# Layer 0's rank projection in two halves of 128 columns, each with a bank and a scaling of its own

## The diff under test

`inner` runs the 4 batches of a tile as two halves of two batches, 128 columns each: 12 matmuls in place of 6, with the same weights loaded for each half, and one signal for each half. The halves go to banks 0 and 4 (even tiles) and 1 and 5 (odd tiles), where before one bank of 0 and 1 held the whole tile. VectorE scales each half in an operation of its own; what comes behind still waits for both.

```diff
+HB = BLK // 2
...
-    ps_h, ps_y, b7 = banks[0:2], banks[2:4], banks[7]
+    ps_h, ps_y, b7 = ((banks[0], banks[4]), (banks[1], banks[5])), banks[2:4], banks[7]
...
-                    dve.wait_ge(s_h, t + 1)
-                    w = wexp[:, ds(t * BLK, BLK)].unsqueeze(2).broadcast_to([P, BLK, TOK])
-                    nc.vector.tensor_tensor(hs[u].rearrange("p (b t) -> p b t", b=BLK),
-                                            ps_h[u][:, 0:BT].rearrange("p (b t) -> p b t", b=BLK), w,
-                                            ALU.mult).then_inc(s_hs, 1)
+                    for half in range(2):
+                        cols = slice(half * HB * TOK, (half + 1) * HB * TOK)
+                        dve.wait_ge(s_h, 2 * t + half + 1)
+                        w = wexp[:, ds(t * BLK + half * HB, HB)].unsqueeze(2).broadcast_to([P, HB, TOK])
+                        m = nc.vector.tensor_tensor(hs[u][:, cols].rearrange("p (b t) -> p b t", b=HB),
+                                                    ps_h[u][half][:, 0:HB * TOK].rearrange("p (b t) -> p b t", b=HB), w,
+                                                    ALU.mult)
+                    m.then_inc(s_hs, 1)
...
-                for k in range(KD):
-                    o = A_OFF + k * P
-                    m = split3(mm, by_batch(ps_h[u][:, 0:BT]), w(0, o), w(1, o), *tokens(t, k),
-                               start=k == 0, stop=k == KD - 1)
-                m.then_inc(s_h, 1)
+                for half in range(2):
+                    for k in range(KD):
+                        o = A_OFF + k * P
+                        x = [xhl[:, ds(t * BLK + half * HB, HB), h * KD + k, :] for h in range(2)]
+                        out = ps_h[u][half][:, 0:HB * TOK]
+                        m = split3(mm, out.rearrange("p (b t) -> p b t", b=HB), w(0, o), w(1, o), *x,
+                                   start=k == 0, stop=k == KD - 1)
+                    m.then_inc(s_h, 1)
```

## What the kernel has to compute

```python
def _L0_cond_ref(x, w, W_base, b_base, As, Bs):    # E = 8 experts, rank R = 16, SCALING = 2
    out = jnp.einsum('btc,oc->bto', x, W_base) + b_base
    h = jnp.einsum('btc,erc->bter', x, As)          # the rank columns: 8 * 16 = 128
    lora = jnp.einsum('bter,eor,be->bto', h, Bs, w)
    return out + lora * SCALING

x = x + _L0_cond_ref(x, cond_8, ...)
x = x + _L1_cond_ref(...)   # top-2 of 8 experts and a shared one, hidden 1024
x = x + _L2_cond_ref(...)   # top-1 of 8 experts, hidden 512
x = x + _L3_cond_ref(...)   # weights mixed by batch
```

## Baseline

| | before |
|---|---|
| measured time, median of 3 (lowest to highest) | 1297.1 us (1296.86 to 1297.7) |
| span of the profiled execution | 1296.7 us |
| TensorE matmuls, busy | 1264.9 us (98%), x11428 |
| TensorE weight loads, busy | 1250.9 us (96%), x11428 |
| VectorE | 1009.0 us (78%) |
| ScalarE | 794.6 us (61%) |
| GpSimd | 448.0 us (35%) |

### Its profile

How to read it: one execution, slowest core, us unless ns; L and a number is a source line. 1 busy time by engine, 2 the same in 40 slices (tenths; PEclk the granted TensorE clock), 3 DMA queues, 4 the chain that set the end, 5 groups by cost and what they waited for, 6 DMA issues and landing times. The chain is left out here.

```text
span 1296.7 us, 34122 instructions
## 1 busy us (share of the span) xinstructions
PE 1264.9 (98%) x11428; PEld 1250.9 (96%) x11428; DVE 1009.0 (78%) x1437; ACT 794.6 (61%) x1241; POOL 448.0 (35%) x622
## 2 busy tenths in 40 slices
PE   7999999999999999999999999999998999999898
PEld 6999999999999999999999999999998999999787
DVE  7778888777777777787777777777776898888575
ACT  3566666666665666666666666666565877777353
POOL 5434224200033223332233223332332466666222
PEclk9999999999999999999999999999999999999899
DMA  5121111100455555555555555555554355553022
GB/s 158 44 99 34 42 56 32 44 4 0 171 181 184 187 179 192 176 188 178 186 183 180 191 175 192 178 186 181 183 186 148 124 179 178 168 187 122 22 51 66
DMA packets 44428, 175.60 MB, mean 135 GB/s; under 512 B 7008, under 2 KB 15456, under 8 KB 44384
## 3 DMA queue, kind: packets, MB, share of 16 engines
q1 hardware_dynamic: 44384, 175.02, 40.3%
HBM read 166.60 MB, written 4.19 MB: 132 GB/s over the span
## 5 line engine op out<-in xcount | busy, mean ns | idle before, releaser
L601 PE MATMUL bank<-xg,whl 128*128 128x256 f32 x1568 | 443.4, 283 | 2.6 <-POOL xg L784 1.9
L602 PE MATMUL bank<-xg,whl 128*128 128x256 f32 x1568 | 441.3, 281 | 0.0
L603 PE MATMUL bank<-xg,whl 128*128 128x256 f32 x1568 | 441.0, 281 | 0.0
L942 ACT ACTIVATE whl<-raw 128x1024 fp32r<-128x1024 f32 x257 | 272.4, 1060 | 192.6 <-PE bank L603 191.4
L1017 DVE TENSOR_TENSOR whl<-raw,whl 128x1024 fp32r<-128x1024 f32 x257 | 322.3, 1254 | 86.8 <-ACT whl L942 86.1
L601 PE MATMUL bank<-ahl,whl 128*128 128x256 f32 x1072 | 303.4, 283 | 5.4 <-DVE ahl L1085 2.9
L603 PE MATMUL bank<-ahl,whl 128*128 128x256 f32 x1072 | 303.1, 283 | 0.0
L602 PE MATMUL bank<-ahl,whl 128*128 128x256 f32 x1072 | 302.5, 282 | 0.0
L601 PEld LDWEIGHTS bank<-xg,whl 128*128 128x128 f32 x1568 | 296.1, 189 | 5.0 <-issue 4.8
L602 PEld LDWEIGHTS bank<-xg,whl 128*128 128x128 f32 x1568 | 295.7, 189 | 0.0
L603 PEld LDWEIGHTS bank<-xg,whl 128*128 128x128 f32 x1568 | 295.1, 188 | 0.0
(11 more groups left out here) (129 smaller groups left out, 1694.2 us busy)
## 6 DMA issues: line engine op xcount, KB each, us to landing
raw<-in_w SPq DMA_DIRECT2D x200, 768.0 KB, 4.3
acc<-in_x SPq DMA_DIRECT2D x8, 512.0 KB, 3.6
parts<-stage SPq DMA_DIRECT2D x96, 32.0 KB, 1.8
out<-gel SPq DMA_DIRECT2D x24, 128.0 KB, 2.4
stage<-in_weight SPq DMA_DIRECT2D x8, 256.0 KB, 2.9
stage<-in_mask SPq DMA_DIRECT2D x8, 256.0 KB, 3.1
parts<-last SPq DMA_DIRECT2D x32, 32.0 KB, 1.8
out<-parts SPq DMA_DIRECT2D x8, 128.0 KB, 2.4
```

The source lines that it names most:

```text
L601: mm(out, w_lo, x_hi, start=start, stop=False, **kw)
L602: mm(out, w_hi, x_lo, start=False, stop=False, **kw)
L603: return mm(out, w_hi, x_hi, start=False, stop=stop, **kw)
L942: se.activation(whl[:, p, 0, 0:GU], raw[:, s % RAWS, 0:GU], ACT.Copy).then_inc(s_whi, 1)
```

## A guess before measuring

TensorE was taken to bound layer 0: 6 more matmuls a tile at 0.1175 us add 11.3 us over 16 tiles, about 3.5 us falls into existing waits, net about 8 us. Forecast 1305 us, range 1298.5 to 1311 us.

## Measured

The kernel needs nearly the same time, 0.34% more.

| | before | after |
|---|---|---|
| measured time, median of 6 runs each | 1297.21 us (1296.7 to 1297.7) | 1301.85 us (1301.44 to 1302.29) |
| ratio, 95% interval | | 1.0034 (1.0024 to 1.0044) |
| span of the profiled execution | 1296.7 us | 1300.5 us |
| last addition of layer 0 starts at | 63.60 us | 69.45 us |
| first low part of layer 1's activations starts at | 73.07 us | 77.40 us |

The kernel became 4.6 us slower. In the traces layer 0 ends 5.85 us later, the first step of layer 1 comes 4.33 us later, and the spans differ by 3.8 us. So two things are to be found: where 5.85 us came from, and where 1.5 us of them went on the way into layer 1.

The account below looks back on a forecast made before the run.

Parts of the forecast that it names:

- the sign: Whole kernel: slower by over 0.2%, chance 0.82; within 0.2% 0.15; faster by over 0.2% 0.03.
- the cause: Layer 0's rank columns: the 128-column weight load, about 108 ns, does not hide behind 128 streamed columns.
- the size: Whole kernel: net about 8 us slower, 1305 us, range 1298.5 to 1311 us.
- That TensorE bounds layer 0 and that the earlier scaling lies on no path that ends last: Layer 0, steady part: 24 back-to-back matmuls of 117.5 ns make a tile's 2.82 us; VectorE idles about 0.7 us.
- That a half costs as much as a whole, 117 ns: Layer 0's rank columns: 6 more matmuls at 0.1175 us add 0.7 us a tile, 11.3 us for 16.
- That about 3.5 us of it fall into waits that TensorE has anyway: Layer 0: waits for split h 2.4, routing 1.1, tokens 0.8 us, 4.3 us at most, absorb about 3.5 us.
- The rival on the slow side: Layer 0's halves: fp32r below 256 columns takes several cycles a column; at four times, 0.21 us each, about 1322 us; chance 0.1.
- The way to no change: Layer 0's halves: the load hides behind 128 columns, halves cost half, extra nil, 1297 us; within 0.2% has chance 0.15.

## Afterwards

### Why the sign and the cause were right and the size was too large

**The main cause.** The kernel became 4.6 us slower because the 96 matmuls more each bring a weight load that the shorter halves don't hide. Each of these matmuls brings its own load of 128 weight columns, and that load takes the loader about 111 ns, with 64 token columns as with 128. Behind 256 token columns it is hidden (a step of about 118 ns from one matmul's start to the next). Behind 128 it is not: the step is 112 ns, so cutting a matmul in two nearly doubles its cost. Twelve halves took 1.34 us where six wholes took 0.71 us, and a tile of layer 0 grew from 2.84 to 3.475 us. Three runs show it. With the matmuls alone in halves, and bank, signal and scaling as before, the steady tile was 3.475 us too and the profiled execution 1300.4 us (full change: 1300.5 us). With quarters of 64 token columns the step stayed at 111 ns and the kernel took 1330.7 us. With 64 weight columns in place of 128, and 128 token columns, the step fell to 60 ns and the kernel took 1298.0 us, no slower than before (ratio 1.0001, 0.9992 to 1.0011).

The Trainium skill, "TensorE: Matmul & The Clock Gate", section "LDWEIGHTS (loading the stationary operand)", states that a load takes about P / 1.2 ns for P weight columns. Estimated from that, it is 107 ns for 128 and 53 ns for 64. The steps measured here, 111 to 112 ns and 60 ns, lie 4 to 7 ns above. The same page, section "Back-to-back issue gap", states that the spacing of matmuls in a stream of pairs is set by both the load and the matmul; its figure of about 81 ns for 128 columns was not met here, where the step was 112 ns.

**The prediction, point by point.**

- That TensorE bounds layer 0 and that the earlier scaling lies on no path that ends last: right. VectorE waited longer for TensorE than before (1.24 us against 0.7 us ahead of an addition), and with the clock up at the same time layer 0 took as long with the two scalings as with one (61.32 and 61.33 us).
- That a half costs as much as a whole, 117 ns, read from the difference between weight loads of 128 and 64 columns (190 and 136 ns, so about 108 ns for 128): the mechanism was right and the size a little off. The reading was in part lucky: other loads of 64 columns in the same trace took 147 ns, which gives 88 ns for 128 by the same rule. The estimate of the load itself, 108 ns, was nearer to the 112 ns measured than the step of 117 ns that was put in the sum. The extra was 0.63 us a tile and not 0.70, and 10.1 us for 16 tiles and not 11.3.
- That about 3.5 us of it fall into waits that TensorE has anyway: too low, and a second term was left out. All the waits were filled. Their idle time is 4.4 us, but counted by the starts of the matmuls they cost 6.0 us. Against that, the clock came up later, at 15.8 us and not at 12.0 us, so that layer 0 had 37 steps at the lower level where it had 19, at 0.095 us more for each: 1.7 us. The sum is 10.1 + 1.7 - 6.0 = 5.8 us, and layer 0 did end 5.85 us later. That 10.1 less the 4.3 us read from the waits also gives 5.8 us is luck, since the two terms that it leaves out nearly cancel. The additions of the two traces show where the time went. They lie 2.0 us apart in tile 0 (counting from 0), 2.05 us in tile 6, and then 0.62 us more apart with each tile up to 5.8 us in tile 12, after which the wait of the last tiles swallows the rest.
- The clock had no term in the sum at all, neither at the start nor behind layer 0. Between the end of layer 0 and the first step of layer 1 the distance shrank by 1.5 us, from 5.85 to 4.33 us, because the clock did not fall there. In the kernel before the granted clock was 0.5 at the start of layer 1, and for 3.2 us the matmuls ran at steps of 213 ns, 15 of them, 95 ns more each than at the upper level: 1.4 us.

The windows of the kernel before at the start of layer 1 (granted clock third from the right):

```profile
66.00:68.00 2.00, 1.81 (x10) 1.84 (x11) 0.75 (x1) 1.82 (x2) 0.58 (x1) 0.68 0.95 353
68.00:70.00 2.00, 2.00 (x12) 2.00 (x11) 0.48 (x1) 1.12 (x2) 1.82 (x4) 0.50 1.00 405
```

and those of the full change, where layer 1 starts at 72.0 us:

```profile
72.00:74.00 2.00, 1.96 (x16) 1.99 (x17) 0.90 (x1) 1.97 (x2) 0.73 (x1) 1.00 1.00 393
```

TensorE idles for the same 2.63 us between the layers in both. One fell to 0.50, that is 1.2 GHz, and the other stayed at 1.00, 2.4 GHz. The other profiles agree. The clock stayed up there in all four executions with halves of 128 weight columns and in the one with quarters. It fell in the three others: before, with halves in the last tile alone, and with 64 weight columns. All runs together bear it out on average: 31 runs of the kernel before had a mean clock of 0.9950, 12 of the full change 0.9964. At 0.7 us for 0.001 the difference is worth 1.0 us, and 5.85 less 1.0 is close to the 4.6 us measured. But nine runs with the matmuls alone in halves had 0.9954, though neither of their two traces has the fall, so a mean clock doesn't tell it reliably.

Why the clock stays up is not settled. Shortening TensorE's wait in the last tiles (from 1.07 to 0.44 us) did not keep it up: that kernel showed the fall and took 1297.5 us. Two explanations were not tested against each other. The kernels that kept it up are those in which TensorE had no wait of over 0.1 us in layer 0, and also those in which layer 1 starts latest, at 71.7 us or later, against 67.8 us or earlier in the others.

- The rival on the slow side, a 128-column matmul at several cycles a column: refuted by the 60 ns step with 64 weight columns. At two cycles a column it would have given 107 ns, which the first trace alone does not tell from a load of 111 ns.
- The way to no change, a load that hides behind 128 token columns: it needs a load of at most 59 ns. Here it took 111 ns; with 64 weight columns it took 60 ns, and then the halves did indeed cost nothing.

So of the 3.3 us between the change of 7.9 us that was forecast and the 4.6 us measured, 1.2 us are the cost of a half. 0.8 us are what the waits, less the slower start, gave back beyond the 3.5 us counted (6.0 - 1.7 = 4.3 us). About 1 us on average is the clock behind layer 0. The rest, 0.3 us, is within the spread of the runs.

### What to carry to other kernels

Before a matmul is cut along its moving columns, take the step between matmuls and the cost of the weight load from the trace: loads of two widths give an estimate of the load's own time by their difference. It is rough. The loads of 64 columns in the trace before took 134 to 147 ns on average, depending on the operation, so the estimates for 128 columns run from 88 to 112 ns, and 111 ns were measured. One of the slower ones:

```profile
L602 PEld LDWEIGHTS bank<-xhl,xg 128*64 128x64 f32 x64 | 9.4, 147 | 0.0
```

For the fp32r matmuls of this kernel the load was free behind 256 moving columns, and at 128 and 64 each piece cost a full load, 111 ns for 128 weight columns, however few columns it moved. One group of plain f32 matmuls fits neither: the eight routing matmuls of 152 columns behind loads of 128 follow each other after 0.13 us in the trace before. Whether their type or something else sets that was not tested. What a change adds to a bound engine comes out less than the sum says when that engine has waits near by. Count them by the starts of the instructions and not by idle time alone (6.0 us against 4.4 us here), and follow the distance between the two traces from tile to tile. Read the clock's level from the steps as well, at the start above all.

### What the runs showed of the hardware that was not expected

The granted clock can fall while TensorE never idles. With quarters it fell at 33.8 us and rose at 40.6 us (0.65 and 0.78 in the two windows of 6 us from 32 to 44 us) with TensorE busy in all of both. With 64 weight columns it was 0.72 from 20 to 26 us, busy 6.00 of 6 us:

```profile
20.00:26.00 6.00, 6.00 (x50) 5.91 (x50) 4.51 (x14) 2.45 (x5) 4.85 (x15) 0.72 0.36 109
```

Ahead of the first fall TensorE had never waited in layer 0. It had run at the lower level up to 30.4 us, then at the upper one for 3.4 us, with 12 routing matmuls and 13 of 64 token columns behind loads of 128 weight columns. Ahead of the other it had waited 1.5 and 1.1 us, besides its 128-column matmuls behind loads of 64. In the four profiled executions with halves behind loads of 128 there was no fall in layer 0.

The clock's first rise moved with the way the matmuls were cut, too. Up to it the profile gives a granted clock of 1.00, but the steps are of 0.213 us, the lower level, for matmuls of 64, 128 and of 256 columns alike behind loads of 128 weight columns. The timeline of the kernel before and then of the full change, where the steps become short:

```profile
11.53 0.41 PE L603 MATMUL bank<-xhl,whl 128*128 128x256 f32 x1
11.75 0.41 PE L601 MATMUL bank<-xhl,whl 128*128 128x256 f32 x1
...
12.14 0.28 PE L603 MATMUL bank<-xhl,whl 128*128 128x256 f32 x1
```

```profile
12.20 0.41 PE L608 MATMUL bank<-xhl,whl 128*128 128x128 f32 x1
12.41 0.41 PE L609 MATMUL bank<-xhl,whl 128*128 128x128 f32 x1
...
15.72 0.32 PE L609 MATMUL bank<-ahl,whl 128*128 128x256 f32 x1
15.87 0.28 PE L610 MATMUL bank<-ahl,whl 128*128 128x256 f32 x1
```

Both start at 7.69 us. The clock rose at about 12.0 us before, and in the four profiled executions with halves at 15.4, 15.5, 15.8 and 17.5 us. With quarters, started at 7.54 us, it rose at 30.4 us. With halves behind loads of 64 weight columns it rose at 10.5 us, and there the steps at the lower level were 0.107 us:

```profile
7.96 0.31 PE L610 MATMUL bank<-xhl,whl 128*64 128x128 f32 x1
8.07 0.31 PE L611 MATMUL bank<-xhl,whl 128*64 128x128 f32 x1
```

So by the steps the weight load slows down with the clock as the matmul does, from 111 to 213 ns for 128 columns and from 60 to 107 ns for 64, and the halves cost 0.213 us each as long as the clock is low. TensorE had no wait between its first matmul of layer 0 and the rise in any of these executions. That matmuls cut short behind full loads delay the rise is what the traces suggest, at one execution each but for the halves; why they should is not shown. The delay cost about 1.7 us with halves, and an estimated 9 us with quarters (86 steps more at the lower level before the rise, 0.1 us each).
